# Folds in operations of 256 elements throughout: a two-layer attention and Fourier-filter kernel on eight cores

**Profiler page.** How to read it: one execution, slowest core, us unless ns; L and a number is a source line. 1 busy time by engine, 2 the same in 40 slices (tenths; PEclk the granted TensorE clock), 3 DMA queues, 4 the chain that set the end, 5 groups by cost and what they waited for, 6 DMA issues and landing times.

```text
span 619.4 us, 8844 instructions; the slowest of 8 cores (614.9 to 619.4 us)
## 1 busy us (share of the span) xinstructions
PE 600.2 (97%) x3198; PEld 497.0 (80%) x3198; DVE 445.1 (72%) x631; ACT 382.8 (62%) x618; POOL 123.5 (20%) x140
## 2 busy tenths in 40 slices
PE   6999999999999999999999999999998999999996
PEld 5789999888877777777777777777777878989996
DVE  4864334553457888897897897886795978987777
ACT  2553232232358988988998998899842035674872
POOL 3100000000030211210220110020073417655005
PEclk9899999999999999999999999999999999999999
DMA  8276977763247964755774582500063025122002
GB/s 249 63 235 226 253 201 224 216 193 137 103 155 182 220 132 107 156 123 116 158 148 121 117 174 70 98 19 18 19 192 102 1 69 166 30 74 99 25 2 103
DMA packets 62019, 78.88 MB, mean 127 GB/s; under 512 B 10100, under 2 KB 44788, under 8 KB 61848
## 3 DMA queue, kind: packets, MB, share of 16 engines
q1 hardware_dynamic: 60104, 72.89, 44.3%
q0 software_dynamic: 1872, 5.43, 2.8%
HBM read 51.96 MB, written 26.29 MB: 126 GB/s over the span
## 4 chain that ended last, share of the span: by engine, by line
PE 77%; DVE 9%; ACT 7%; issue 4%; DMA 3%; SPq 0%; DVEq 0%; ACTq 0%
PE a_ps L587 16%; PE a_ps L590 8%; PE a_ps_m L192 6%; PE p_ps L1065 5%; PE a_ps L238 5%; PE a_ps L239 5%; PE a_ps L722 5%; PE a_ps L720 5%; PE a_ps L721 5%; PE f_ps_b L1275 4%; PE f_ps_a L1256 3%; PE f_ps_i L1297 3%; PE f_ps_f L1238 3%; ACT x L249 2%; DVE a_mx L226 1%
## 5 line engine op out<-in xcount | busy, mean ns | idle before, releaser
L226 DVE TENSOR_REDUCE a_mx<-a_ps_m 128x1 fp32r<-128x1024 f32 x96 | 117.1, 1219 | 31.1 <-PE a_ps_m L192 31.1
L266 DVE TENSOR_TENSOR a_pl<-x,xt 128x1024 fp32r<-128x1024 f32 x96 | 117.8, 1227 | 18.9 <-ACT xt L257 18.7
L249 ACT ACTIVATE x<-a_ps 128x1024 f32<-128x1024 f32 x96 | 98.1, 1022 | 27.6 <-PE a_ps L239 24.0
L257 ACT ACTIVATE xt<-x 128x1024 fp32r<-128x1024 f32 x96 | 101.8, 1060 | 2.8
L587 PE MATMUL a_ps<-vd,xt 128*128 128x512 f32 x288 | 88.1, 394 | 0.0
L238 PE MATMUL a_ps<-a_q,a_k 128*128 128x512 f32 x192 | 76.3, 398 | 0.8 <-ACT x L249 0.8
L720 PE MATMUL a_ps<-xt,vd 128*128 128x512 f32 x192 | 75.4, 393 | 0.5 <-ACT x L284 0.5
L722 PE MATMUL a_ps<-a_pl,vd 128*128 128x512 f32 x192 | 75.6, 394 | 0.0
L721 PE MATMUL a_ps<-xt,vd 128*64 128x512 f32 x192 | 75.5, 393 | 0.0
L239 PE MATMUL a_ps<-a_q,a_k 128*128 128x512 f32 x192 | 75.3, 392 | 0.0
L587 PEld LDWEIGHTS a_ps<-vd,xt 128*128 128x128 f32 x288 | 54.5, 191 | 12.0 <-issue 0.3
(11 more groups left out here) (179 smaller groups left out, 1043.2 us busy)
## 6 DMA issues: line engine op xcount, KB each, us to landing
qk_scr<-x SPq DMA_DIRECT2D x24, 512.0 KB, 3.2
a_q<-qk_scr SPq DMA_DIRECT2D x36, 256.0 KB, 6.0
a_k<-qk_scr SPq DMA_DIRECT2D x36, 256.0 KB, 6.5
wp<-in_L_conv_w_qkv SPq DMA_DIRECT2D x8, 768.0 KB, 6.6
v_scr<-x SPq DMA_DIRECT2D x24, 256.0 KB, 3.4
vd<-v_scr SPq DMA_DIRECT2D x12, 512.0 KB, 8.7
w_scr<-xt POOLq DMA_DIRECT2D x8, 509.2 KB, 4.6
rb<-rec_scr SPq DMA_DIRECT2D x12, 256.0 KB, 4.0
```

The costliest lines, as they stand in the source:

```text
L226: dve.reduce_max(att.mx[:, r, c:c + 1], att.ps_m[:, :], axis=AX.X).then_inc(att.max_read, 1)
L249: act.activation(att.prob[:, s % RP, :], att.ps_s[:, s % RS, :], ACT.Exp, scale=1 / math.sqrt(D)).then_inc(att.exp_done, 1)
L257: act.activation(att.ph[:, s % RP, :], att.prob[:, s % RP, :], ACT.Copy).then_inc(att.hi_done, 1)
L266: dve.tensor_tensor(att.pl[:, w, :], att.prob[:, w, :], f(att.ph[:, w, :]), ALU.subtract).then_inc(att.lo_done, 1)
```

**Timings so far.**

| | before |
|---|---|
| median of 3 runs | 622.06 us |
| the profiled execution: its own time | 621.17 us |
| its span, slowest core (core 3) | 619.4 us |
| spans of the eight cores | 614.9 to 619.4 us |
| busy: PE, DVE, ACT, POOL | 97%, 72%, 62%, 20% |
| chain that ended last: PE, DVE, ACT, issue, DMA | 77%, 9%, 7%, 4%, 3% |
| core 3, 514 to 521 us: busy PE, DVE, ACT, POOL | 6.74, 6.56, 3.65, 6.53 us of 7 |
| core 3, 521 to 528 us | 6.67, 6.90, 4.96, 6.84 us of 7 |
| core 3, 528 to 536 us | 7.49, 7.82, 5.01, 7.84 us of 8 |
| core 3, 536 to 543 us | 7.00, 5.42, 5.75, 0.67 us of 7 |

**Computes.**

```python
def _L1_conv_ref(x, w1, b1, w2, b2):
    ...
    xf = jnp.fft.rfft2(xv, axes=(-2, -1), norm='ortho')
    xf = jnp.transpose(xf, (0, 1, 3, 4, 2))
    xr, xi = (jnp.real(xf), jnp.imag(xf))
    xr, xi = _complex_mul(xr, xi, w1)
    xr, xi = _complex_add(xr, xi, b1)
    magnitude = jnp.sqrt(xr * xr + xi * xi + 1e-08)
    mask = (magnitude > SPARSITY_THRESHOLD).astype(xr.dtype)
    xr = xr * mask
    xi = xi * mask
    xr, xi = _complex_mul(xr, xi, w2)
    xr, xi = _complex_add(xr, xi, b2)
    ...
    out = jnp.fft.irfft2(xf, s=(H, W), axes=(-2, -1), norm='ortho')

x = x + _L0_conv_ref(_gn(x), L0_conv_w_qkv, L0_conv_b_qkv, L0_conv_w_proj, L0_conv_b_proj)
x = x + _L1_conv_ref(_gn(x), L1_conv_w1, L1_conv_b1, L1_conv_w2, L1_conv_b2)
```

**Modification.**

`fold_step` does the first level in four operations of 256 elements instead of two of 512. The second level is as before. The count that PE waits for is 8 instead of 6, and it holds for both engines that fold.

```diff
@@ def fold_step(eng, xs, ev, t, done, base):
     lo, hi = xs[:, t, 0:HALF], xs[:, t, HALF:N]
-    eng.tensor_tensor(ev[:, t, :], lo, hi, ALU.add).then_inc(done, 1)
-    eng.tensor_tensor(hi, lo, hi, ALU.subtract).then_inc(done, 1)
-    eng.wait_ge(done, base + 2)
+    for c in (slice(0, QUAD), slice(QUAD, HALF)):
+        eng.tensor_tensor(ev[:, t, c], lo[:, c], hi[:, c], ALU.add).then_inc(done, 1)
+    for c in (slice(0, QUAD), slice(QUAD, HALF)):
+        eng.tensor_tensor(hi[:, c], lo[:, c], hi[:, c], ALU.subtract).then_inc(done, 1)
+    eng.wait_ge(done, base + 4)
     e, o = row(ev[:, t, :]), row(hi)
     for k, op in enumerate((ALU.add, ALU.subtract)):
         eng.tensor_tensor(out(xs[:, t, k * QUAD:(k + 1) * QUAD]), e[:, :, 0, :], e[:, :, 1, :], op).then_inc(done, 1)
-    eng.wait_ge(done, base + 4)
+    eng.wait_ge(done, base + 6)
     for k, op in enumerate((ALU.add, ALU.subtract)):
         eng.tensor_tensor(out(ev[:, t, k * QUAD:(k + 1) * QUAD]), o[:, :, 0, :], o[:, :, 1, :], op).then_inc(done, 1)
 
 
-FOLDS = 6
+FOLDS = 8
```

**Predicted.** From 514 to 536 us the chain runs mostly through DVE's turn 0 masks and splits, with PE nearly full: 1.0 to 2.0 us gained, at most 0.2 us lost, sum -1.3 us, so 620.7 us, range 619.5 to 622.3.

**Effect.** Change in run time: -0.25%.

In runs of both kernels side by side the changed kernel took 620.43 us against 621.76 us (medians of 17 runs each). The ratio to the kernel before is 0.9975, with a 95% interval of 0.9964 to 0.9985: about 0.25% or 1.55 us faster. The ratio leaves out the slow runs, 4 of 17 before and 2 of 17 after, in which the cores of a die ran at a lower granted clock and the kernel took 650 to 688 us; the medians above include them.

The account below looks back on a forecast made before the run.

Parts of the forecast that it names:

- The mechanism: Filter stage, 514 to 536 us: shorter POOL operations free DVE's turn 0 masks and splits sooner; DVE gains about 2 us.
- what PE recovers: Filter stage: PE gets only part of DVE's gain, 0.99 us recorded waits plus about as much again; path 1.0 to 2.0 us shorter.
- what is given back: After 536 us, longer folds hold some DVE operations at 1.15 instead of 0.72 us; costs 0.2 us at most.
- That the hold is tied to the length of one POOL operation: A DVE operation seems held until the running POOL operation ends; a shorter one, 1.00 instead of 1.48 us, frees it sooner.
- The number of held operations: About four DVE operations of the chain beside folds of 512 elements, 0.55 us each, about 2 us for DVE.
- The slack behind the folds: Folds end before PE's first transpose, some 4 us in the projection stage and some 5 us in the filter stage.
- The prediction's way to a slower time: Each added POOL operation holds DVE once more, spreading its loss past 536 us: about 623.4 us; slower by over 0.2%: 0.07.
- The projection stage: DVE works 0.2 to 0.3 us longer there, which its later idle time takes up.

**Why the prediction was right, and which terms were mis-sized.**

The prediction was 620.7 us, 1.3 us faster than before. The change made the kernel 0.25% faster (ratio 0.9975, interval 0.9964 to 0.9985), about 1.55 us; from the first normalization of turn 1 to the end it took 1.7 us off on core 3. The mechanism was right. Both terms of the sum were too small, what PE recovers (2.1 us against a middle of 1.5) and what is given back (0.4 us against 0.2), and in part the two misses cancel.

**The main cause.** A DVE operation that reads two tensors of SBUF is held up by the POOL operation that is running. POOL's folds of turn 1 run beside DVE's operations on the spectrum of turn 0, which had the chain of waits: the sum of squares (96x272), the mask made from it (96x544) and the split of the masked values. Level-one folds of 512 elements held a mask (0.72 us alone) to 1.70 us; folds of 256 hold it to 1.14 us. With the split in these three folds alone the ratio was 0.9974 (0.9958 to 0.9991); with the split only in the projection stage it was 1.0004 (0.9988 to 1.0021). DVE's busy time between the first normalization and the first transpose fell from 27.03 to 25.02 us, PE's waits went, and that stretch shrank from 28.4 to 26.3 us. From 514 to 536 us the chain that ended last, 71% DVE's masks, sums, splits and normalizations before, runs through PE alone after.

**That the hold is tied to the length of one POOL operation** was read from the trace before and holds: the same mask takes 0.72 us without folds, 0.87 beside folds of 128 elements, 1.14 beside 256, 1.70 beside 512, and 2.87 us beside a POOL operation of 1024 elements that takes 2.38 us. The ends fit too: the masks of 1.70 and of 2.87 us each end 0.59 us after the POOL operation that was running when they started (517.64 against 517.05 us, and 547.48 against 546.89). Splitting does not lessen POOL's work, which took longer in total each time, so it isn't a shared bandwidth. The Trainium skill says the same in "SBUF — State Buffer", section "Who interferes with whom": a DVE instruction with two SBUF inputs contends with a GpSimd instruction that reads SBUF, and the ports that the two engines share are an exclusive lock. The trace agrees with these durations. Not held are DVE's operations with one input in PSUM: those of the forward transform take 0.41 to 0.45 us both beside the folds and without them. But two inputs in SBUF are not needed for a hold: DVE's normalization (128x1024) reads one tensor of SBUF, took 0.80 us all three times without the folds, and 1.22 and 1.23 us in the kernel before in the two places where POOL folds beside it.

**The number of held operations** was put at four, masks and the like beside level one, at 0.55 us each. These four are there: 1.33 to 0.77 and 1.53 to 0.97 us for two sums, 1.70 to 1.14 and 1.69 to 1.15 us for two masks, 2.2 us in all. They are not all: the second normalization went from 1.22 to 0.86 us and a third sum from 0.83 to 0.43, while one split grew by 0.17 and another fell by 0.12, so that DVE gained some 2.9 us before the new losses. The normalization and the third sum stood beside POOL operations of 256 elements before and after, so their gain comes from where they fall among these, and the forecast had no term for it.

**What PE could recover** was put at 1.0 to 2.0 us, of which 0.99 us were recorded waits and the rest gaps behind matmuls that nothing reads. It was 2.1 us, a little above that range: PE is now busy for 26.30 us of 26.30. The recorded waits showed only half of what there was to gain; the gaps between the starts of PE's operations showed the rest. That PE would be the next bound is shown by the kernel without any fold of turn 1: DVE loses another 5.7 us of busy time, and the stretch another 0.1 us.

**What is given back** was undersized, 0.2 us at most against a measured 0.4. The folds end 2.4 us later after the first normalization (25.1 us against 22.7), where 0.5 us a tile, 1.5 us, was forecast; it is (24.2 - 21.7) / 3 = 0.8 us a tile, mostly because DVE also holds POOL, and each added operation can be held anew. Unheld, a fold of 512 elements takes 1.29 us and two of 256 take 1.42 us together, 0.13 us more or 0.8 us in the six that were split; beside DVE's masks, normalization and splits two of 256 take up to 2.70 us. So two masks and a split of the last blocks now run beside folds, at 1.15, 1.14 and 0.94 us instead of 0.72 each, which adds 1.07 us to DVE, and ACT and then PE wait for the last of them: from the first transpose to the first inverse transform it is 8.3 us instead of 7.9. The gain of 2.1 us at the first transpose is 1.7 us at the first inverse transform and at the end of the span.

**The slack behind the folds** was read from the kernel before (some 5 us to PE's first transpose). The change spends it from both sides: PE comes 2.1 us sooner and POOL ends 2.4 us later. 26.3 - 25.1 = 1.2 us are left. With level one at 128 elements DVE's masks fell to 0.87 us, but the folds took 27.1 us, PE waited 2.0 us for them, on three cores of the traced execution the granted clock fell around that wait, and the kernel was as fast as before (0.9999, 0.9981 to 1.0017). The prediction's way to a slower time was that DVE's loss is only spread over more POOL operations and reaches past the stretch. It was not only spread: against the 19.36 us that DVE is busy there without folds, the loss fell from 7.7 to 5.7 us. A part of it did reach past the stretch, and cost the 0.4 us; more than 2.1 us would have been needed for a slower time.

**The projection stage** does not show in the time, as forecast: the split there alone gave 1.0004. DVE and POOL fold side by side, and there DVE's two operations of 256 take 1.72 us together where one of 512 took 1.65. DVE's folds took 0.3 us longer in all, as forecast.

**What to carry to other kernels.**

Where DVE is on the chain of waits and POOL works beside it on SBUF, compare the durations of one DVE operation in different company: if it grows with the length of POOL's operation, cutting POOL's operations shorter can free DVE, even though POOL takes longer. It isn't free for DVE either: POOL works longer and holds operations that ran alone before (1.07 us here). Do it as far as POOL's own deadline and the next engine allow: here the first cut took 0.56 of the 0.98 us by which a mask was held, and a second one used up the slack of the folds. Judge a local change from a mark inside its stage on every core, not from spans, which here differed between cores by 4.5 us before and 7.6 us after, for other reasons.

**What the runs showed of the hardware.**

The hold does not depend on the size of the DVE operation that is held. In the projection stage operations of 3 elements, which take 0.16 us, took 0.73 and 1.29 us while POOL ran operations of 544 elements (the timelines of DVE and then of POOL of the kernel with the split in the projection stage alone, core 3):

```profile
476.10 0.73 DVE L125 TENSOR_TENSOR small<-mv,mean 128x3 f32<-128x3 f32 x1
476.86 0.16 DVE L127 SCALAR_TENSOR_TENSOR small<-small 128x3 f32<-128x3 f32 x1
477.06 1.29 DVE L129 SCALAR_TENSOR_TENSOR small<-small 128x3 f32<-128x3 f32 x1
```

```profile
475.45 1.36 POOL L986 TENSOR_TENSOR vd<-p_staged,vd 128x544 fp32r<-128x544 f32 x1 [2.17 <-ACT vd L1005]
477.00 1.33 POOL L986 TENSOR_TENSOR vd<-p_staged,vd 128x544 fp32r<-128x544 f32 x1 [0.19 <-ACT vd L1005]
```

The first ends at 476.83, as POOL's operation ends (476.81); the middle one falls into the gap and is not held.

With level one at 128 elements PE waited for the folds on every core (2.0 us on core 3; the first transpose came 28.2 to 28.3 us after the first normalization on all eight). On three of them the granted clock fell with this wait, on core 6 to 0.52 over 4 us, which is near the lower of its two levels, 1.2 of 2.4 GHz; on the other five it stayed at 1.00. Why these three isn't shown, and only one execution of this kernel was traced. There the part took 107.1 to 108.4 us instead of 105.4 to 105.8. So a wait on PE can cost more than its own length, and not on every core.
